# Reordering TensorE's queue in the last tile of a DLRM tower: pair products ahead of a Gram, a third layer between two halves

**Profiler page.** The page is one execution under the profiler, slowest core; times in us unless marked ns, Lnnn a source line. Parts: engine busy times, 40 slices in busy tenths (PEclk is TensorE's granted clock), DMA queues, the critical chain, the costliest instruction groups (busy, mean ns, idle before and its releaser), DMA issues.

```text
span 113.0 us, 3913 instructions
## 1 busy us (share of the span) xinstructions
PE 100.3 (89%) x1595; PEld 68.7 (61%) x1595; DVE 80.8 (72%) x255; ACT 56.7 (50%) x170; POOL 73.1 (65%) x79
## 2 busy tenths in 40 slices
PE   3989999999997999999599799998698789995992
PEld 3734544544453454586476389996486677982990
DVE  1499999699999859943779988744479856974021
ACT  4200717065452521633978999104699787654211
POOL 2777767877777877777777777677767776300000
PEclk9999999999999999999999999999999999999999
DMA  1889999999961111111222122212111211200000
GB/s 44 200 299 402 379 383 392 399 402 396 252 195 54 45 55 48 46 46 52 57 65 55 49 68 54 52 46 70 52 52 46 73 49 46 52 6 0 6 0 1
DMA packets 6948, 14.09 MB, mean 125 GB/s; under 512 B 3090, under 2 KB 4242, under 8 KB 6547
## 3 DMA queue, kind: packets, MB, share of 16 engines
q1 hardware_dynamic: 4626, 9.13, 23.2%
q0 software_dynamic: 2304, 4.72, 14.9%
HBM read 13.84 MB, written 0.00 MB: 123 GB/s over the span
## 4 chain that ended last, share of the span: by engine, by line
POOL 51%; PE 20%; issue 17%; DMA 5%; DVE 4%; ACT 1%
POOL rows L301 49%; PE acc L812 7%; PE gram L795 4%; DMA last_rows<-joined,last_at 3%; POOL last_rows L307 3%; DVE pair_dots L419 2%; PE turned L764 2%; PE top L833 2%; DMA ids_sb<-in_ids_dram 2%; PE top L826 2%; PE gram L781 1%; PE top L840 1%; DVE vecs L326 1%; PE turned L852 1%; ACT pair_dots L597 1%
## 5 line engine op out<-in xcount | busy, mean ns | idle before, releaser
L301 POOL DMA_INDIRECT rows<-in_tbl_dram,ids_sb x54 | 55.3, 1025 | 17.5 <-issue 16.2
L419 DVE COPY_PREDICATED pair_dots<-over,gram 27x64 f32<-27x64 int32 (+2 forms) x128 | 27.1, 211 | 8.6 <-ACT pair_dots L597 6.7
L597 ACT ACTIVATE pair_dots<-gram 27x64 f32<-27x64 f32 (+1 forms) x128 | 26.6, 208 | 9.1 <-PE gram L781 4.1
L378 DVE TENSOR_SCALAR onehot<-wanted,row 128x512 bf16<-128x512 int16 x64 | 20.3, 371 | 3.0 <-ACT wanted L597 1.7
L307 POOL DMA_INDIRECT last_rows<-joined,last_at x18 | 17.0, 944 | 5.5 <-issue 5.5
L597 ACT ACTIVATE vecs<-top 128x512 f32<-128x512 f32 (+1 forms) x9 | 9.9, 1100 | 18.6 <-PE top L742 18.6
L597 ACT ACTIVATE vecs<-turned 128x512 f32<-128x512 f32 (+3 forms) x14 | 13.2, 962 | 11.0 <-PE turned L755 10.2
L728 PE MATMUL top<-onehot,table 128*128 128x512 bf16 (+1 forms) x72 | 16.2, 355 | 0.4 <-DVE onehot L378 0.2
L812 PE MATMUL acc<-pair_dots,w_pair 128*128 128x128 f32 x128 | 15.9, 278 | 0.4 <-issue 0.4
L735 PE MATMUL top<-onehot,rest 128*128 128x512 bf16 (+1 forms) x72 | 15.6, 356 | 0.1
L742 PE MATMUL top<-onehot,low 128*128 128x512 bf16 (+1 forms) x72 | 15.6, 356 | 0.0
(11 more groups left out here) (42 smaller groups left out, 69.8 us busy)
## 6 DMA issues: line engine op xcount, KB each, us to landing
table<-chunks SPq DMA_DIRECT2D x7, 512.0 KB, 10.5
pair_dots<-dense_rows SPq DMA_DIRECT2D x1, 1024.0 KB, 17.5
w_pair<-pair_weights SPq DMA_DIRECT2D x1, 1024.0 KB
w_again<-dense_weights SPq DMA_DIRECT2D x1, 1024.0 KB
rows<-in_tbl_dram,ids_sb POOLq DMA_INDIRECT x54, 3.3
wanted<-ids_by_field SPq DMA_DIRECT2D x1, 768.0 KB, 8.3
table<-chunks SPq DMA_DIRECT2D x4, 128.0 KB, 2.7
w_sb<-in_W_top_dram SPq DMA_DIRECT2D x1, 512.0 KB
```

Source lines behind the costliest of these rows:

```text
L301: pool.indirect_dma_start(out=rows[:, t, n, :], out_offset=None, in_=tables[f], in_offset=bass.IndirectOffsetOnAxis(ap=ids_sb[:, t, f:f + ...
L378: dve.tensor_scalar(chunk_rows(m, c), wanted[:, m, :], row[:, c:c + 1], None, ALU.is_equal).then_inc(onehot_made, 1)
L419: last = dve.copy_predicated(dot_cells(t, h, q, g, j, w - j), rows_over.to_broadcast([N, w - j, HALF]), gram_cells(t, h, q, RUN * g + j - ...
L597: return act.activation(dst, src, ACT.Copy)
```

**Old kernel.**

| what | value |
|---|---|
| time, median of 3 runs | 115.29 us (114.91 to 115.92) |
| profiled execution | 114.8 us, its span 113.0 us |
| TensorE matmul busy | 100.3 us (89%) |
| VectorE busy | 80.8 us (72%) |
| ScalarE busy | 56.7 us (50%) |
| GpSimd busy | 73.1 us (65%) |
| granted TensorE clock | full in all 40 slices |

**Computes.**

```python
# 512 samples, 26 fields, D = 128, float32
e = jnp.stack([tbl_f[ids[:, f]] for f in range(26)], axis=1)        # 512 x 26 x 128
combined = jnp.concatenate([r_dense_features[:, None, :], e], axis=1)   # 512 x 27 x 128
interactions = jnp.einsum('bnd,bmd->bnm', combined, combined)       # a 27 x 27 Gram per sample
z = jnp.concatenate([r_dense_features, interactions[:, triu_i, triu_j]], axis=1)
h = jnp.concatenate([z, r_dense_features], axis=1)                  # 512 x 607
h = jnp.maximum(h @ W_top1 + b_top1, 0.0)                           # 512 x 512
h = jnp.maximum(h @ W_top2 + b_top2, 0.0)                           # 512 x 256
y = h @ W_top3                                                      # 512 x 1
```

**Change tried.** Only the order of TensorE's queue changes, and two of four spare products at its end fall away. The first half of tile 2's pair products goes ahead of the last tile's first Gram; the last tile's fourth Gram goes between the two output halves of tile 2's second layer; tile 2's third layer goes between the halves of the last tile's pair products. The queues of the other engines are as they were.

```diff
             transposes_last(3)
+            pair_products(2, 0)
             grams_last(0)
             transposes_last(4)
-            pair_products(2, 0)
             transposes_last(5)
             pair_products(2, 1)
             transposes_last(6)
...
             second_layer_ended(2, 0)
+            grams_last(3)
             second_layer_ended(2, 1)
-            grams_last(3)
-            third_layer(2)
-            stay_warm(3, 7, 1)
             stay_warm_last(1, 1)
             stay_warm_last(2, 1)
-            stay_warm_last(3, 1)
             pair_products(3, 0)
+            third_layer(2)
             pair_products(3, 1)
```

More of the change, by code:

```diff
@@ L852, in spare_products @@
                     pe.matmul(bank[:, :], low[:, 1, 0:P], low[:, 1, 0:512], start=True, stop=True, skip_group_check=True)
-            def stay_warm(t, n, products):
-                pe.wait_ge(laid_under, t * 2 * NQ + n)
-                spare_products(turned[0], products)
             def stay_warm_last(n, products):
```

**Predicted.** It took TensorE as bound by its program order and by ScalarE's and VectorE's copies that empty its banks. 2.1 - 1.5 + 0.5 = +1.1 us, plus perhaps 0.2 of issue gaps, gave 116.6 us, range 115.6 to 117.9.

**Outcome.** The kernel now needs 1.8% more time.

The kernel with the change took 118.50 us (median of 10 runs, 117.02 to 119.95) against 115.68 us before (10 runs, 114.91 to 116.94). The ratio of the two is 1.0176, 95% interval 1.0135 to 1.0217, about 2.0 us slower, and it leaves out those executions of the changed kernel that took over 1.5% longer than its fastest, at a lower granted clock; the plain medians lie 2.4%, or 2.8 us, apart. The profiled execution after took 119.4 us, more than the median, with a span of 117.6 us. So its parts, not its total, are compared with the earlier trace rows.

A forecast was written before the change was run, and what follows sets the result against it.

The forecast's parts named there:

- the Gram waits for lay-over and products, and the copies pass that on: Last tile: first Gram ends near 93.85 instead of 90.17, second starts 2.6 us later, fourth is 2.1 us late.
- the rival, a stall absorbed downstream: Last tile: copies absorb the stall, only TensorE's 1.1 us shift remains, ending at 114.9 us; chance of within 1%: 0.33.
- some comes back: Last products follow the lay-over, 1.2 us behind the fourth Gram instead of 2.7: minus 1.5; third layer inside them costs 0.5.
- I expect the clock to stay full through the longer idle: TensorE's idle of some 2.3 us before tile 2's products: granted clock stays full; a fall would make it worse, no size given.

The follow-up runs named there:

- the first part alone: Only the first half of tile 2's pair products moved ahead of the last tile's first Gram, against the kernel before: 119.73 us against 116.48, ratio 1.0335.
- the filled stall: Changed kernel plus ten spare products ahead of tile 2's first pair products: 117.85 us against 116.48 for the kernel before, ratio 1.0175.
- the fuller stall: Changed kernel plus fourteen spare products ahead of tile 2's first pair products: 119.13 us against 115.33 for the kernel before.
- the other part alone: Changed kernel with the first half of tile 2's pair products put back behind the last tile's first Gram: 115.06 us against 116.48 before, ratio 0.9898.

**Why the prediction was right or wrong.**

The direction was right, and the ratio of 1.0176 on the 115.29 us that were known beforehand gives 117.3 us, inside the range of 115.6 to 117.9 us. The size was not: I forecast 116.6, a loss of 1.1 us with perhaps 0.2 more, and the loss is 2.0 us by that ratio and 2.8 by the medians (118.50 against 115.68); 118.50 lies above my range. That the ratio falls inside is in part luck: a fall of the clock that I didn't expect is in most of the executions behind it.

In what follows, the lay-over is VectorE's last copy of tile 2's Grams, and the stretch is the time from its end to the end of the span in a trace.

**The main cause.** Tile 2's first products need tile 2's last lay-over. Put ahead of the last tile's first Gram, they hold that Gram back until the lay-over has ended and they have run, and ScalarE and VectorE, which must empty the Gram and so set the pace of the last tile, have nothing to do meanwhile. Ahead of their copies of this Gram ScalarE's idle time went from 0.83 to 6.01 us in the changed kernel's trace and VectorE's from 1.40 to 6.61, and still to 4.57 and 5.17 with the clock kept full. With this move alone the kernel took 119.73 us against 116.48, a ratio of 1.0335. With the rest of the change alone it took 115.06, a ratio of 0.9898 (0.9806 to 0.9990), though its one trace shows no gain.

**The step "the Gram waits for lay-over and products, and the copies pass that on" held in kind and was 0.4 us too small.** I had the second Gram 2.6 us late. In the whole change with TensorE's idle time filled by spare products, at full clock, it began 9.1 us behind the lay-over's end (99.32 - 90.26), against 5.9 before (95.93 - 90.02): 3.2 us late. The fourth Gram ended 2.5 us late by the same measure (104.67 - 90.26 against 101.92 - 90.02), where I had 2.1. ScalarE took up the first Gram 0.3 us after its modelled end, a handover that I had left out.

**The wait and the products don't cost alike.** In one run the first Gram waited for the same lay-over, with ten spare products ahead of it, and tile 2's products stayed behind it. Its stretch was 23.4 us, against 23.0 in the run with neither the wait nor the move but the same rest of the change; the times were 115.64 and 115.06 us. With the products in front the stretch was 25.0 and the time 117.85. So the rival, a stall absorbed downstream, is right for the wait by itself, and wrong once 2 us of products stand between it and the Gram.

**The step "some comes back" was right in kind and mis-sized in both terms.** Before, the last products began 2.6 us after the fourth Gram's end (104.49 - 101.92; I had read 2.7). With the idle time filled it was 1.3 us (106.00 - 104.67). That gives back 1.2, where I had 1.5. The third layer between the two halves cost 0.8, where I had 0.5: from the first of those products to the end of the span are 9.3 us (115.3 - 106.00) against 8.5 before (113.0 - 104.49). Its own products take 0.5; the rest is that two halves of 1.95 and 1.89 us take more than the 3.57 of one run. At full clock the sum is 2.5 - 1.2 + 0.8 = 2.1 us, which but for rounding is what the stretch shows (25.0 against 23.0), where mine was 1.1.

**The step "I expect the clock to stay full through the longer idle" failed.** TensorE idled for 3.73 us in the changed kernel's trace, the granted clock fell to 0.50 during it, and the 16 product instructions took 3.75 us instead of 2.02 as with the idle time filled. The stretch was 26.5 us instead of 25.0. It is not an accident of one trace. In a second trace of the same kernel the idle time was 2.58 us, the clock fell less than 1 us after the products had begun, and they took 3.24 us. Over all executions whose clock is on record, it was below 1.00 in 15 of 16 of the changed kernel, and in 5 of 20 of the kernel before. In the first set the changed kernel took 117.02 us at a mean clock of 1.00, 117.47 to 118.55 at 0.985, 118.98 to 119.74 at 0.971, and 119.40 and 119.95 at 0.956 and 0.957. Spare products in the idle time kept the last tile's clock full in both traces of such runs, but the times were no clear gain (ten: 117.85 us, 1.4 above the kernel before; fourteen: 119.13 us, 3.8 above), as the clock also falls in some executions between 55 and 62 us, ahead of anything that the change touches. The Trainium skill, TensorE: Matmul & The Clock Gate, section "Part 1: The HAM clock gate (the "warmup" mystery)", says that "the default state is throttled, and activity releases the throttle"; the traces agree in the last tile, with 0.50 behind idle times of 2.58 us and more, and full clock where spare products had cut the idle time to 0.98 and 1.00.

**How much is wait and how much is clock stays open.** The stretches give the wait 2.0 us and the fall 1.4. But the 23.0 us before are from one quick execution, and the times at full clock show less of the wait: the changed kernel once 117.02 us, 1.3 above the median before, and with spare products 0.8 and 1.0 us above the kernel before at full clock on one chip, where that kernel's own times at full clock scatter by 2.3 us, and 1.7 on another. On the other side, one execution with the move alone took 119.52 us at a mean clock of 0.999, some 3 us above the kernel before. So an estimate from these times and stretches is 1 to 2 of the 2.8 us for the wait and the rest for the fall; nothing measured narrows it.

**What to carry to other kernels.**

Before moving work ahead on a queue in program order, ask what it waits for and which engines are fed by what it now stands in front of. Here 2 us of ready-made demand on the wrong side of a Gram starved the two engines that pace the last tile, while the wait by itself, with the products left behind the Gram, cost some 0.4 us. An idle time of TensorE of 2 or 3 us is also a risk to its clock, and should be priced as a range, not as a constant. When early parts of a run scatter by more than the effect, measure from the event that the moved work waits for to the end of the span.

**What the runs showed of the hardware that I had not expected.**

- At half clock the last tile's first Gram (27 columns) took no longer: 2.00 us for 128 instructions in the run of the first part alone, with the granted clock at 0.50 over 94 to 96 us, against 1.99 before and 1.89 with the filled stall at full clock. The layer's products (128 columns) nearly doubled, 3.75 against 2.02 us. It doesn't hold for every narrow product: in the second trace of the changed kernel, where the clock fell during the second Gram, its 64 instructions took 1.26 us against 1.07 in every other trace.
- The clock can fall without a long idle time. In the second trace of the changed kernel it fell again after 100 us, behind idle times of 1.20 and 0.66 us with short work between them, and the second layer's eight products took 1.92 us instead of 1.06. It need not: with 1.18 and 0.67 us at the same place the run with ten spare products kept it full.
- The clock fell between 55 and 62 us too, in traces of three kernels (the change, its first part alone, the fuller stall), though up to there the queue is that of the kernel before, whose trace shows no fall. TensorE had waited there for gathered rows, 1.78, 1.66 and 1.71 us, against 1.37 in the kernel before; but the run of the other part alone waited 1.62 and kept its full clock.
